# Packing the pair sums of a factorised interaction layer into 14 weight slots a half instead of 16, with one half's packing done by transfers

### What is the reference?

```python
e = jnp.stack([tbl_f[ids[:, f]] for f in range(26)], axis=1)          # (512, 26, 32)
x1 = jnp.einsum('bik,bjk,hij->bhk', e, e, W1) + b1[None, :, None]     # (512, 128, 32)
x2 = jnp.einsum('bik,bjk,hij->bhk', x1, e, W2) + b2[None, :, None]
z = jnp.sum(jnp.concatenate([x1, x2], axis=1), axis=-1)               # (512, 256)
h = jnp.maximum(jnp.concatenate([z, dense_ctx], axis=1) @ W_top1 + b_top1, 0.0)
h = jnp.maximum(h @ W_top2 + b_top2, 0.0)
y = h @ W_top3
```

### Which lines change?

The pairs of a half are put into another order of rows. The 13 fields are split into A (4), B (5) and E (4); the first 32 rows hold the squares and the pairs inside the groups, and the other rows the pairs between groups. The triples inside a half then lie in a rectangle of 32 rows by 13 fields, which one copy or transfer moves into the free partitions 96 to 127, and in four strips of 29 rows, which fill one slot of their own: 14 slots a half. Products take 17 instructions a half instead of 13. The joins write straight into `w12t`, with ScalarE starting them by copies, and `own_w` with its later copies is gone. The sync queue moves half 0 in every block; in blocks 1 to 3 VectorE did this before. In those blocks four fields instead of two are turned straight into `diag` by VectorE. The comparison that makes the second block's one-hot rows is split in two and comes earlier, and the loads on the sync queue change order.

```diff
+MIXED = 2 * NP
+FW = MIXED + HALF * HALF + 1
+A, B, E = range(0, 4), range(4, 9), range(9, HALF)
+X, LATER = E[0], E[1:]
+OTHERS = range(0, X)
+SEGMENTS = [[(B, 4)], [(A, 3), (A, 1)], [(B, 3), (B, 1)], [(A, 2), (B, 2)]]
+SEG = len(SEGMENTS)
...
-    OWN = [9, 11, 12]
-    N_OWN = len(OWN)
-    SHORT = 7
-    MOVES = [(7, 0, 32, N_OWN + 7, ALONE), (7, 32, tri(8), N_OWN + 8, ALONE),
-             (10, 0, 32, N_OWN + 9, ALONE), (10, 32, 64, N_OWN + 10, ALONE), (10, 64, tri(11), N_OWN + 11, ALONE),
-             (8, 0, tri(9), 0, 64)]
-    PACKS = 5
-    MOVED = 16 * (1 + len(MOVES))
+    PACKS = 3
+    MOVED = 16 * 2
+    MOVED2 = 16 * (len(E) - 1)
     ASIDE = 16 * (QUARTERS + 1)
-    PER_CHUNK = N_OWN + HALF
+    PER_CHUNK = 1 + HALF
     N_SLOTS = NCH * PER_CHUNK
     def slot_of(c, s):
         return c * PER_CHUNK + s
     def l_of(c, s):
-        return HALF * c + OWN[s] if s < N_OWN else HALF * (1 - c) + s - N_OWN
+        return HALF * c if s == 0 else HALF * (1 - c) + s - 1
     def rows_of(s):
-        ends = [row + end - first for _, first, end, slot, row in MOVES if slot == s]
-        if N_OWN <= s < N_OWN + SHORT:
-            ends = [ALONE + tri(SHORT)]
-        return max(ends + [tri(OWN[s] + 1) if s < N_OWN else NP + 1])
-    STAY = [s for s in range(PER_CHUNK) if rows_of(s) < ALONE]
-    MOVE = [s for s in range(PER_CHUNK) if rows_of(s) >= ALONE]
-    DIRECT = range(24, NF)
+        return ROWS * (len(E) - 1) + SECOND - FIRST if s == 0 else P
+    DIRECT = range(22, NF)
     PARTS = [[(N_PICK, 15), (0, 7), (15, 22), (7, N_PICK), (22, NF)]]
-    PARTS += [[(0, HALF), (HALF, 20), (20, 24)]] * (BLOCKS - 1)
-    LAG = 6
+    PARTS += [[(0, HALF), (HALF, 18), (18, 22)]] * (BLOCKS - 1)
...
+        def first_to(c):
+            return T[c][ALONE:ALONE + FIRST, HALF * (1 - c):HALF * (2 - c), :]
+        def first_from(c):
+            return T[c][0:FIRST, HALF * c:HALF * (c + 1), :]
+        def second_to(c, k):
+            return T[c][ROWS * k:ROWS * k + SECOND - FIRST, HALF * c, :]
+        def second_from(c, k):
+            return T[c][FIRST:SECOND, HALF * c + E[k], :]
...
-            sp.dma_start(small[0][:, :, :, :].rearrange("p f h r -> p (f h r)"), small_in[0]).then_inc(s_small[0], 16)
             load_w2(sp, 1)
             sp.dma_start(sent[:, :], next_in[0:1, :].to_broadcast([P, N_NEXT * P])).then_inc(s_sent, 16)
+            sp.dma_start(small[0][:, :, :, :].rearrange("p f h r -> p (f h r)"), small_in[0]).then_inc(s_small[0], 16)
...
+            def pack_chunk0(b):
+                sp.wait_ge(s_T, NG * b + GROUPS)
+                sp.dma_start(first_to(0), first_from(0)).then_inc(s_moved, 16)
+                for k in range(1, len(E)):
+                    sp.dma_start(second_to(0, k), second_from(0, k)).then_inc(s_moved2, 16)
+                sp.wait_ge(s_moved, MOVED * b + 16)
+                sp.dma_start(second_to(0, 0), second_from(0, 0)).then_inc(s_moved, 16)
+            def send(b):
+                sp.wait_ge(s_y, b + 1)
+                sp.dma_start(out[b * P:(b + 1) * P, :].rearrange("p o -> o p"), y[:, :]).then_inc(s_out, 16)
+            pack_chunk0(0)
             sp.wait_ge(s_T, NG)
             for q in range(QUARTERS):
                 sp.dma_start(across[q * ROWS:q * ROWS + HALF, :, :],
                              alone()[:, q * N_CROSS:(q + 1) * N_CROSS, :]).then_inc(s_aside, 16)
             sp.dma_start(T[0][ALONE:ALONE + HALF, NF, :], alone()[:, HALF - 1, :]).then_inc(s_aside, 16)
-            for b in range(BLOCKS):
-                sp.wait_ge(s_y, b + 1)
-                sp.dma_start(out[b * P:(b + 1) * P, :].rearrange("p o -> o p"), y[:, :]).then_inc(s_out, 16)
+            for b in range(1, BLOCKS):
+                pack_chunk0(b)
+                send(b - 1)
...
+            def start_own(c):
+                act.wait_ge(s_set, 2)
+                act.wait_ge(s_F, HALF * (c + 1))
+                fields = (1, 0, HALF)
+                for row, column, n in ((0, 0, HALF), (IN_E, COL_IN_E, FIRST - IN_E)):
+                    nc.scalar.copy(own_at(c, 0, row, fields, (0, 1, n)), own_pair(c, 0, column, fields, (0, 1, n)))
+                nc.scalar.copy(own_at(c, 0, INSIDE, fields, (0, SEG, SEG), (0, 1, SEG)),
+                               own_pair(c, 0, COL_E + len(B), fields, (0, STEP, SEG), (0, 1, SEG)))
+                nc.scalar.copy(second_at(c, 0, E_AB, (0, 1, len(A))),
+                               own_pair(c, X, COL_A + len(B), (0, STEP, len(A))))
+                nc.scalar.copy(second_at(c, 0, E_AB + len(A), (0, 1, len(B))),
+                               own_pair(c, X, COL_E, (0, 1, len(B)))).then_inc(s_start, 1)
+            def start_cross(c):
+                act.wait_ge(s_F, NF)
+                nc.scalar.copy(cross_at(c, NP, (0, 1)), F_at(HALF * (1 - c), FW - 1, (1, 0, HALF), (0, 1, 1))
+                               ).then_inc(s_start_cross, 1)
...
+            start_own(1)
+            start_cross(0)
+            start_cross(1)
...
-            def heat_next():
+            def heat_next(h):
                 dve.wait_ge(s_sent, 16)
-                for h in range(FOLDS):
-                    last = nc.vector.tensor_scalar(hot[:, N_PICK:N_PICK + N_NEXT, h, :], next_places,
-                                                   row_of_f[:, h:h + 1], None, ALU.is_equal)
-                last.then_inc(s_hot_next, 1)
+                nc.vector.tensor_scalar(hot[:, N_PICK:N_PICK + N_NEXT, h, :], next_places, row_of_f[:, h:h + 1],
+                                        None, ALU.is_equal).then_inc(s_hot_next, 1)
...
-            def multiply(b, f):
-                c, j = divmod(f, HALF)
-                f0 = HALF * c
-                dve.wait_ge(s_turned, turned_by(b, f0, f + 1))
-                last = nc.vector.tensor_tensor(pairs[c][:, :, tri(j):tri(j + 1)], embT[b % 2][:, :, f0:f + 1],
-                                               embT[b % 2][:, :, f:f + 1].to_broadcast([P, ROWS, j + 1]), ALU.mult)
-                if j == HALF - 1:
-                    last.then_inc(s_pairs, 1)
+            def rows_at(c, row, n):
+                return pairs[c][:, :, row:row + n]
+            def emb_at(b, c, fields):
+                dve.wait_ge(s_turned, turned_by(b, HALF * c + fields[0], HALF * c + fields[-1] + 1))
+                return embT[b % 2][:, :, HALF * c + fields[0]:HALF * c + fields[-1] + 1]
+            def square(b, c):
+                fields = emb_at(b, c, range(HALF))
+                return nc.vector.tensor_tensor(rows_at(c, 0, HALF), fields, fields, ALU.mult)
+            def inside(b, c, group, j, row=None):
+                row = row_inside(group, j)[0] if row is None else row
+                return nc.vector.tensor_tensor(rows_at(c, row, j), emb_at(b, c, group[0:j]),
+                                               emb_at(b, c, group[j:j + 1]).to_broadcast([P, ROWS, j]), ALU.mult)
+            def beside(b, c, f, group, row):
+                return nc.vector.tensor_tensor(rows_at(c, row, len(group)), emb_at(b, c, group),
+                                               emb_at(b, c, range(f, f + 1)).to_broadcast([P, ROWS, len(group)]),
+                                               ALU.mult)
+            def inside_a(b, c):
+                for j in range(1, len(A)):
+                    inside(b, c, A, j)
+            def inside_b(b, c, first=1, end=len(B)):
+                for j in range(first, end):
+                    inside(b, c, B, j)
+            def a_beside_b(b, c):
+                for i in (0, 2):
+                    out = rows_at(c, A_B + len(B) * i, 2 * len(B)).rearrange("p r (i j) -> p r i j", i=2)
+                    nc.vector.tensor_tensor(
+                        out, emb_at(b, c, A[i:i + 2]).unsqueeze(3).to_broadcast([P, ROWS, 2, len(B)]),
+                        emb_at(b, c, B).unsqueeze(2).to_broadcast([P, ROWS, 2, len(B)]), ALU.mult)
+                    breathe()
+            def e_beside_others(b, c, k):
+                beside(b, c, E[k], OTHERS, E_AB + len(OTHERS) * k)
+                breathe()
+            def inside_e(b, c):
+                beside(b, c, X, LATER, X_E)
+                for j in range(1, len(LATER)):
+                    last = inside(b, c, LATER, j, IN_E + tri(j - 1))
+                last.then_inc(s_pairs, 1)
+            def rest(b, c):
+                square(b, c)
+                breathe()
+                a_beside_b(b, c)
+                for k in range(len(E)):
+                    e_beside_others(b, c, k)
+                inside_e(b, c)
...
-            def pack(b, c):
+            def pack_first(b, c):
                 dve.wait_ge(s_T, NG * b + GROUPS * (c + 1))
-                nc.vector.tensor_copy(short_to(c), short_from(c)).then_inc(s_packed, 1)
-                if c == 1 and b == 0:
+                nc.vector.tensor_copy(first_to(c), first_from(c)).then_inc(s_packed, 1)
+            def pack_second(b, c):
+                if b == 0:
                     dve.wait_ge(s_aside, ASIDE)
```

(299 more changed lines are left out.)

87 lines of the change are left out of this document (54 added, 33 removed).

### Where does the old version spend its time?

The page is one execution under the profiler, slowest core; times in us unless marked ns, Lnnn a source line. Parts: engine busy times, 40 slices in busy tenths (PEclk is TensorE's granted clock), DMA queues, the critical chain, the costliest instruction groups (busy, mean ns, idle before and its releaser), DMA issues.

```text
span 149.4 us, 3288 instructions
## 1 busy us (share of the span) xinstructions
PE 137.7 (92%) x1162; PEld 125.9 (84%) x1162; DVE 106.3 (71%) x550; ACT 99.3 (66%) x210; POOL 85.6 (57%) x93
## 2 busy tenths in 40 slices
PE   0996999998899599999999999999999999999994
PEld 0964886966799498898999999899999989999992
DVE  7576999999999999997099999109999800408000
ACT  7643588999968986647667856766796576660032
POOL 4777767777777777777777787777775000000000
DMA  0999991000121111000010101010010000000000
GB/s 13 327 272 406 359 278 48 13 13 13 19 41 33 24 28 17 13 13 10 17 13 13 18 15 13 13 18 13 9 20 13 0 0 4 0 0 0 4 0 0
DMA packets 5484, 7.94 MB, mean 53 GB/s; under 512 B 2056, under 2 KB 3840, under 8 KB 5340
## 3 DMA queue, kind: packets, MB, share of 16 engines
q1 hardware_dynamic: 2716, 6.32, 13.1%
q0 software_dynamic: 2752, 1.41, 6.2%
HBM read 7.46 MB, written 0.00 MB: 50 GB/s over the span
## 4 chain that ended last, share of the span: by engine, by line
PE 54%; DVE 25%; issue 8%; DMA 6%; ACT 4%; POOL 2%; DVEq 0%
PE ring L808 25%; PE z_ps L826 17%; PE h_ps L875 6%; DMA emb<-in_tbl,idx 4%; DVE embT L547 4%; ACT diag L367 3%; DVE pairs L561 2%; DVE w12t L641 2%; DVE kept L528 2%; POOL emb L347 2%; DVE own_w L599 2%; DVE own_w L611 2%; DVE kept L532 1%; DVE hot L516 1%; DVE own_w L602 1%
## 5 line engine op out<-in xcount | busy, mean ns | idle before, releaser
L347 POOL DMA_INDIRECT emb<-in_tbl,idx x86 | 84.8, 986 | 28.0 <-issue 25.3
L808 PEld LDWEIGHTS ring<-diag,pairs 128*96 128x96 f32 (+1 forms) x512 | 48.7, 169 | 4.1 <-issue 1.9
L808 PE MATMUL ring<-diag,pairs 128*96 128x108 f32 (+1 forms) x512 | 50.1, 259 | 2.1 <-ACT diag L367 0.9
L561 DVE TENSOR_TENSOR pairs<-embT 128x32 f32<-128x32 f32 (+12 forms) x104 | 35.5, 381 | 11.4 <-PE ring L808 10.9
L394 ACT COPY room_t<-ring 96x432 f32<-96x432 f32 (+1 forms) x64 | 32.3, 516 | 14.5 <-PE ring L808 14.5
L367 ACT COPY diag<-embT 32x128 f32<-32x128 f32 (+2 forms) x56 | 33.7, 602 | 1.8 <-DVE embT L547 1.2
L826 PE MATMUL z_ps<-room_t,w 124*128 124x128 f32 (+7 forms) x256 | 30.7, 277 | 0.8 <-ACT w L440 0.7
L826 PEld LDWEIGHTS z_ps<-room_t,w 124*128 124x128 f32 (+7 forms) x256 | 29.3, 191 | 1.7 <-ACT w L440 0.9
L547 DVE STREAM_TRANSPOSE embT<-emb 128x32 f32<-128x32 f32 x104 | 17.5, 216 | 2.2 <-DMA emb<-in_tbl,idx 2.1
L796 PE MATMUL ring<-w1f,room_t 128*128 128x352 f32 x52 | 16.3, 462 | 1.7 <-DMA room_t<-in_w 1.7
L374 ACT COPY F<-ring 128x352 f32<-128x352 f32 x26 | 11.1, 456 | 8.6 <-PE ring L796 6.7
(11 more groups left out here) (72 smaller groups left out, 120.0 us busy)
## 6 DMA issues: line engine op xcount, KB each, us to landing
room_t<-in_w SPq DMA_DIRECT2D x6, 256.0 KB, 10.6
emb<-in_tbl,idx POOLq DMA_INDIRECT x86, 2.4
top<-in_top SPq DMA_DIRECT2D x1, 1026.5 KB
w<-in_small SPq DMA_DIRECT2D x1, 896.0 KB, 8.2
w<-in_small SPq DMA_DIRECT2D x1, 640.0 KB, 10.6
wz_nat<-in_wz SPq DMA_DIRECT2D x1, 640.0 KB, 11.5
F<-in_next SPq DMA_DIRECT2D x1, 448.0 KB, 9.3
w_nat<-in_w SPq DMA_DIRECT2D x1, 352.0 KB, 2.9
```

The costliest lines, as they stand in the source:

```text
L347: nc.gpsimd.indirect_dma_start(emb[b % 2][:, f, :], None, tables[f], bass.IndirectOffsetOnAxis(ap=idx[:, b, f:f + 1], axis=0)).then_inc(s_ ...
L561: last = nc.vector.tensor_tensor(pairs[c][:, :, tri(j):tri(j + 1)], embT[b % 2][:, :, f0:f + 1], embT[b % 2][:, :, f:f + 1].to_broadcast([ ...
L808: last = nc.tensor.matmul(sums_ps(n)[0:ROWS_OF[c], i * WIDE:(i + 1) * WIDE], pairs[c][:, r, :], diag[:, r, :, :], start=True, stop=True)
```

### How long did it take before?

| | before |
|---|---|
| median of 3 runs | 151.28 us (150.77 to 151.74) |
| profiled execution: its time, its span | 151.26 us, 149.4 us |
| TensorE matmul busy | 137.7 us (92%), 1162 instructions |
| TensorE weight loads busy (overlap the matmuls) | 125.9 us (84%) |
| VectorE busy | 106.3 us (71%), 550 instructions |
| ScalarE busy | 99.3 us (66%), 210 instructions |
| GpSimd (gathers) busy | 85.6 us (57%) |
| chain that ended last | TensorE 54%, VectorE 25%, issue 8%, DMA 6%, ScalarE 4%, GpSimd 2% |
| granted TensorE clock | 1.00 throughout |

### Did it help?

The edit cost 2.0% of the run time.

The changed kernel took 154.31 us (median of 4 executions, 153.25 to 154.96) against 151.03 us: slower, ratio 1.020, 95% interval 1.013 to 1.028, so the sign is clear and whether it is more than 2% is not. The prediction was 147.5 us and faster. Ratios leave out executions over 1.5% above the fastest of their kernel and medians keep them, so a ratio here is not the quotient of the medians beside it.

The account below looks back on a forecast made before the run. The prediction took VectorE to bound the kernel until 60.9 us and TensorE after. Its terms, 2.75 + 0.8 + 1.2 - 0.5 - 0.5 = 3.75 us saved, gave 147.5 us, range 145.2 to 150.0.

Parts of the forecast that it names:

- TensorE's four slots less in a block: Second-layer matmuls of blocks 1 to 3: four fewer at 0.23 us each, saving 0.92 us a block, 2.75 us in all.
- Packing copies at the hand-over: VectorE to TensorE near 60.9 us: larger first copy releases all but one slot, start moves to 59.9, saving 0.8 us.
- Direct transposes: Blocks 2 and 3: eight more 32x32 VectorE transposes, 1.7 us, TensorE waiting; partly covered by free time, charged 0.5 us.
- The split comparison: Ahead of the hand-over: 2.20 us comparison on the chain, split and put where VectorE waited for gathers, credited 1.2 us.
- eight more products: Block 0 on VectorE: eight added products, claimed to cost about 0.5 us.
- The joins: VectorE's joins: 84 instructions a half against 81, at 0.107 us each, fewer elements in the own half; no gain.

### Why was the prediction wrong?

The main cause of the slowdown is a part of the change that looks like a side matter: in block 1 VectorE turns four fields instead of two straight into the spread tile (`diag`), and does so ahead of the packing that TensorE waits for. That is eight more 32x32 transposes of 0.218 us. TensorE is idle for 2.46 us ahead of its weighing there, and does it at a granted clock of 0.50, the 1.2 GHz level, until 69 us. With two fields in block 1, and all else as in the changed kernel, it took 151.59 us instead of 154.31; four fields in blocks 1 to 3 of the old kernel, and nothing else changed, took that from 151.26 to 153.59. The clock is the larger part: with unused matmuls in TensorE's idle stretches, and VectorE's work as it was, the changed kernel took 151.89 us.

The parts show best in executions whose mean clock was 1.00: the changed kernel with the idle stretches filled took 151.86 us (median of nine), the one with two fields in block 1 took 150.58 and 150.63, the old one about 151.1. As an estimate, which rests on those two executions, the transposes cost 1.3 us by themselves, the lost clock 2.4, and all else gains 0.5. The fall of the clock does not hang on the transposes alone: with two fields in all of blocks 1 to 3 the mean clock was below 1.00 in twelve of twelve executions, and the kernel took 151.52 us all the same.

- **TensorE's four slots less in a block, forecast 0.92 us each.** Right: 6.45 instead of 7.34 us in each of blocks 1 to 3, and no wait for the transfers that pack the first half. From the start of block 1's sums the chain is 2.1 us shorter: 2.7 less 0.6 that block 2's sums wait for.
- **Packing copies at the hand-over, forecast to save 0.8 us.** Right: from the first copy to TensorE's start 1.16 instead of 2.17 us, the copy of 1,664 elements 1.03 us, one more slot 0.22 us behind.
- **Direct transposes, forecast to matter in blocks 2 and 3 only, 0.5 us.** This is the step that failed. Their price was right and so was the wait later (0.6 us, at block 2's sums), but block 1 has them too, and there they lie on the chain between the joins and the packing: 5.09 instead of 3.15 us. The forecast counted them only in the blocks in which VectorE had time to spare.
- **TensorE's clock was left out, which put its cost at nothing.** This is the second failed step. Before, TensorE filled its waits with the matmuls of z1 and three slots that needed no packing; the change puts z1 earlier and lets all slots wait. The granted clock fell to 0.50 and fourteen slots took 5.94 us, 3.36 with the clock kept: 2.6 us in the profiled execution. The Trainium skill, "TensorE: Matmul & The Clock Gate", section "Part 1: The HAM clock gate", says that the array idles at 1.2 GHz, that activity releases 2.4 GHz, and that the count of slow matmuls differs from run to run. The trace agrees: the granted clock is 0.50 or 1.00 but in the windows in which it changes, and its mean was 0.967 to 0.989 in four executions.
- **The split comparison, forecast to gain 1.2 us, and eight more products, 0.5 us.** Both wrong, together by 2.7 us: the joins start 2.0 us later instead of 0.7 earlier. VectorE's first choosing among picked rows starts at 16.70 instead of 16.30 us, since TensorE's picks wait for a table that lands at 13.5 us and then run at half clock; with the clock kept there by unused matmuls it starts at 16.02, so the picks would have left little of the 1.2 us in any case. And from there to the joins it takes 18.1 instead of 16.5 us. How much of these 1.6 us is the count of products, and how much that more of them are left until the last fields are in, no run tells apart.
- **The joins, forecast to gain nothing.** Right: from their start to the turning 22.75 us (34.80 to 57.55) against 22.76 (32.84 to 55.60).

The sum from the traces: packing starts 3.9 us later (2.0 before the joins, 1.9 transposes), the hand-over gives back 1.0, the weighing takes 2.8 more, blocks 1 to 3 give back 2.1: 3.6 us, against 3.5 between the spans. The forecast was 3.75 us the other way, so it was off by 7.25 us in the profiled execution: 2.7 ahead of the joins, 1.9 for the transposes in block 1, 2.6 for the clock. The first is as large as the others, and no run put the order of block 0 back. Without the lost clock about 1 us is left, which agrees with the 0.7 us that the kernel with the filled gaps lies above the old one.

That putting z1 back between the transposes and the weighing would keep the clock without unused matmuls is likely from the traces, but was not tried.

### What carries over to other kernels?

Ask of every instruction that a change adds where it stands in each stage, the ramp-up block above all: the same eight transposes cost 0.6 us or nothing in the steady blocks and over 2 us, with the clock that went with them, in the block where VectorE leads. Where another engine's delay leaves TensorE idle, price the delay and the half clock of the matmuls that follow; work that needs nothing from the late engine belongs in that gap.

### What did the runs show of the hardware?

The granted clock fell after short idle stretches: TensorE was idle for 2.1 us ahead of the first picks, and the clock read 1.00 when the picks began and 0.50 about a microsecond later, until 18 us, with TensorE busy all the while. Windows of the changed kernel:

```profile
12.00:14.00 2.00, 0.32 (x3) 0.35 (x4) 1.15 (x3) 0.07 (x1) 1.69 (x2) 1.00 1.02 412
14.00:16.00 2.00, 2.00 (x15) 2.00 (x14) 1.21 (x5) 1.32 (x4) 1.39 (x3) 0.65 1.02 408
16.00:18.00 2.00, 2.00 (x11) 2.00 (x11) 1.23 (x3) 0.36 (x1) 1.64 (x2) 0.50 1.13 361
18.00:20.00 2.00, 2.00 (x12) 1.47 (x12) 1.74 (x7) 0.56 (x2) 1.44 (x2) 0.99 1.08 242
```

The old kernel's early wait for a load, 1.7 us, kept 1.00 in its profile. Nor does the length of one idle stretch settle it: with unused matmuls in the changed kernel's late idle time alone, TensorE was idle earlier, for 1.72 us up to 58.10 us, and the clock fell:

```profile
56.00:58.00 2.00, 0.39 (x4) 0.20 (x2) 2.00 (x13) 0.21 (x1) 1.70 (x2) 1.00 0.15 16
58.00:60.00 2.00, 1.90 (x10) 1.68 (x11) 1.95 (x16) 0.64 (x2) 1.39 (x3) 0.58 0.07 8
```

With two fields straight into the spread tile in block 1 it was idle for 1.78 us up to 57.99 us, and the clock stayed:

```profile
56.00:58.00 2.00, 0.22 (x3) 0.03 (x2) 2.00 (x13) 0.13 (x1) 1.39 (x3) 1.00 0.05 8
58.00:60.00 2.00, 1.76 (x14) 1.45 (x14) 1.95 (x17) 1.07 (x2) 1.70 (x2) 1.00 0.08 16
```

Whether the clock falls differs between executions of one kernel, and shows as spread: the mean clock of the changed kernel was 0.989 in one and 0.967 in another, with 153.25 and 154.73 us, and the four executions of the old kernel with the transposes added took 152.48, 152.69, 154.50 and 154.85 us.
